# A four-layer graph network without its filler matmuls in two stages

## The chip, the cores and the metric

The kernel runs on one core of one Trainium2 chip. The core has a matmul engine (TensorE, PE in the rows), a vector engine (DVE), an activation engine (ACT), a general engine (GpSimd, POOL) and a queue processor (SyncE, SP). Each runs its own instruction stream and waits for the others by semaphores. The metric is the time of one execution on the device in microseconds (us), the median of several runs.

## The reference, cut to what matters

3125 nodes and 53125 edges with 128 features each. Four graph layers, each as `x = x + layer(relu(layernorm(x)))`:

```python
h = jnp.maximum(_layernorm(x, axis=-1), 0.0)
x = x + L0(h)   # edge features summed to both ends, then a two-layer network
h = jnp.maximum(_layernorm(x, axis=-1), 0.0)
x = x + L1(h)   # edge features summed to the destination, then a two-layer network
h = jnp.maximum(_layernorm(x, axis=-1), 0.0)
x = x + L2(h)   # two graph convolutions with degree normalization
h = jnp.maximum(_layernorm(x, axis=-1), 0.0)
# L3: a network over each edge, its mean at the destination, a network over the nodes
m_in = jnp.concatenate([h[row], h[col], edge_attr], axis=-1)
messages = jax.nn.relu(m_in @ msg_w1 + msg_b1) @ msg_w2 + msg_b2
summed = jax.ops.segment_sum(messages, col, num_segments=num_nodes)
x = x + update(h, summed / counts)
```

The edges are sorted by destination. The filler matmuls that the change is about compute nothing that any of this reads.

## The kernel before

Nodes stand in 25 blocks of 128, edges in 416 tiles of 128, two tiles make a pair (208 pairs), and two pairs make a group (104 groups). Five stages follow each other, each a block of instruction streams of its own that begins when all engines have ended the one before:

- loading and setting up, to about 20 us;
- the scatter stage `place_and_count`, 20 to 566 us;
- sums over blocks, the first two layers and the convolution layer, to about 929 us;
- the last edge pass `sum_window_messages`, whose node tables are made from 912 us on, to 1461 us;
- the node network of the last layer and the store, to 1483 us.

**The scatter stage** sorts the edge features by source block into a table in HBM and at the same time counts edges between blocks and sums features by destination. SP loads the edge rows of a group (ring of 8). For each group PE computes a rank (`rank`: L885, four L876, L889): the place of every edge in its source block, from one-hot blocks (L812, by DVE) and the running bases (L777, by ACT). DVE takes the own rank of each edge (L818, L823, L827) and POOL scatters the rows with four indirect transfers (L753), one for a tile. For each pair DVE makes two wide one-hots (L805), ACT a low one-hot (L770, L773), and PE multiplies them: four wide products (L905, 384 and 216 columns), the features by destination (four L911, f32) and the counts (two L914). DVE adds the result into the tables (`collect`: L837, L839), two pairs behind. The order on each engine is that of the code, written out pair by pair without a loop. Before the even pair of group g PE computes the rank of group g + 1; at the even pair DVE waits for that rank, marks the blocks of group g + 2 (L812), collects, and goes on to the one-hots of the odd pair. Rings: 3 result banks, 4 pairs of one-hots.

Ahead of each pair `place_and_count` calls `stream_ones` (L380): matmuls of a 128x128 tile of ones with 512 columns of ones, into a bank of PSUM (`IDLE_BANK`) that nobody reads. It is three of them before most pairs (`WARM_PAIR`), and 16 before every 32nd (`WARM_UP`).

**The last edge pass** takes one pair of tiles per step. POOL gathers two tiles of projected source rows (L2119, ring of 16), waiting only for the sum that read the buffer 16 steps before. SP loads the edge features and a window of destination projections. PE turns the edge features (`turn_rows`, L2239), multiplies them (`product`, L2263 and L2264, two steps behind) and sums finished messages by destination (`total`, L2250, eight steps behind); ACT copies the turned rows (L2191) and does the relu (L2198); DVE adds product and gathered rows (L2150), makes one-hots (L2132, L2140) and adds the sums into the result (L2159). Each step of `turn_rows` begins with four streams of ones (`WARM_SLOT`), into the bank that the turned rows overwrite right after. 16 more stand once ahead of the first step.

Other stages stream ones as well: 83 matmuls in all, at the beginning of seven pieces of work.

Of the kernel before, what the change touches and what calls it, by code (L numbers as in the profile page):

```python
# [43 lines left out]
BANK = 512  # L44
# [25 lines left out]
PRING = 3  # L70
# [4 lines left out]
HOTB = 4  # L75
WINB = 8
WARM_UP = 16
WARM_SLOT = 4
WARM_PAIR = 3
WARM_SHORT = 12  # L80
LAST_BANK = 7
WARM_EVERY = 32


class Signal:
# [59 lines left out]
def build(nc, x, src, dst, ea, l0, l1, l2, l3, out):  # L145
    ctx = ExitStack()
    with ctx:
# [13 lines left out]
        def on(register):  # L161

            def wrap(f):
                @register
                def _(eng):
                    if Signal.path != FAST:
                        f(eng)
                    else:
                        with eng.If(eng.value_load(flags[0:1, Signal.path:Signal.path + 1], min_val=0, max_val=1)):
                            f(eng)  # L170
            return wrap
# [205 lines left out]
        def stream_ones(pe, bank, times):  # L377

            for _ in range(times):
                pe.matmul(acc[:, bank * BANK:(bank + 1) * BANK].rearrange("p (a n) -> p a n", n=P), ones_b[:, :],  # L380
                          ones_b[:, :].rearrange("p (a n) -> p a n", a=1).broadcast_to([P, BANK // P, P]), start=True, stop=True)
# [318 lines left out]
        def place_and_count():  # L700
# [7 lines left out]
            def at_bank(i):  # L708
                return i % PRING * 2 * BANK

            R_AT = PRING * 2 * BANK
            IDLE_BANK = 2 * PRING + 1
            RANKS = KC * NK

            def row_group(g):
                q = g % ROWG
                return h_rows[:, q, :, :] if q < HROWS else more_rows[:, q - HROWS, :, :]

            with nc.Block(no_gpsimd_drain=True) as block:
                @on(block.sync)  # L720
                def _(sp):
                    for g in range(GROUPS):
                        q, e = g % ROWG, g * KC * P
                        if g >= ROWG:
                            sp.wait_ge(pair_done.h, pair_done.at((g + 1 - ROWG) * PG))
                            sp.wait_ge(scattered[q].h, scattered[q].at(SC * (g // ROWG)))
                        if g < GROUPS - 1:
                            sp.dma_start(row_group(g)[:, :, 0:D], ea[e:e + KC * P, :].rearrange("(c p) f -> p c f", p=P)).then_inc(row_in[q].h, 16)
                        else:
                            sp.dma_start(row_group(g)[:, 0:KC - 1, 0:D], ea[e:(EC - 1) * P, :].rearrange("(c p) f -> p c f", p=P)).then_inc(row_in[q].h, 16)  # L730
                            sp.dma_start(row_group(g)[0:ELAST, KC - 1, 0:D], ea[(EC - 1) * P:E, :]).then_inc(row_in[q].h, 16)
                        if g == ROWG:
                            load_rest(sp)
                        if g == 6 * ROWG:
                            sp.wait_ge(vec.h, vec.at(1))
                            sp.dma_start(x_nm[:, 0:NB - 1, :], x[0:(NB - 1) * P, :].rearrange("(b p) f -> p b f", p=P)).then_inc(loaded.h, 16)
                            sp.dma_start(x_nm[0:NLAST, NB - 1, :], x[(NB - 1) * P:N, :]).then_inc(loaded.h, 16)
                    sp.wait_ge(loaded.h, loaded.at(16 * 23))
                    for q in range(ROWG):
                        sp.wait_ge(scattered[q].h, scattered[q].at(SC * GROUPS // ROWG))  # L740
# [132 lines left out]
                @on(block.tensor)  # L873
                def _(pe):
                    def shared(h, j, t0, t1):
                        return pe.matmul(acc[:, R_AT + t0 * NK:R_AT + t1 * NK].rearrange("p (t k) -> p t k", k=NK), ones_b[:, :],  # L876
                                         block_hot[:, h, j:j + 1, :].broadcast_to([P, t1 - t0, NK]), start=False, stop=False)

                    def rank(g):

                        pe.wait_ge(blocks_hot.h, blocks_hot.at(g + 1))
                        if g >= 1:
                            pe.wait_ge(based.h, based.at(g))
                        h = g % 2
                        pe.matmul(acc[:, R_AT:R_AT + RANKS + NK].rearrange("p (t k) -> p t k", k=NK), ones[0:1, 0:P],  # L885
                                  bases[:, h:h + 1, :].broadcast_to([1, KC + 1, NK]), start=True, stop=False)
                        for j in range(KC):
                            shared(h, j, j + 1, KC + 1)
                        pe.matmul(acc[:, R_AT:R_AT + RANKS], lower_b[:, :], block_hot[:, h, :, :].rearrange("p t k -> p (t k)"), start=False, stop=True)                          .then_inc(ranked.h, 1)  # L889

                    rank(0)
                    for i in range(PAIRS):
                        g, q, c = i // PG, i // PG % ROWG, i % PG * 2
                        stream_ones(pe, IDLE_BANK, WARM_UP if i % WARM_EVERY == 0 else WARM_PAIR)
                        if c == 0 and g + 1 < GROUPS:
                            rank(g + 1)
                        pe.wait_ge(hots_made.h, hots_made.at(i + 1))
                        pe.wait_ge(lows_made.h, lows_made.at(i + 1))
                        if i >= PRING:

                            pe.wait_ge(taken.h, taken.at(i + 1 - PRING))
                        o, h, v, o2 = at_bank(i), i % HOTB * 2, i % WINB * 2, at_bank(i) + NB * WS
                        for to, b0, b1 in ((o, 0, HBLOCKS), (o + BANK, HBLOCKS, NB)):
                            for j in range(2):
                                pe.matmul(acc[:, to:to + (b1 - b0) * WS].rearrange("p (b w) -> p b w", w=WS)[:, :, 0:W],  # L905
                                          low_hot[:, h + j, :], wide_hot[:, h + j, b0 * W:b1 * W].rearrange("p (b w) -> p b w", w=W),
                                          start=j == 0, stop=j == 1)
                        if c == 0:
                            pe.wait_ge(row_in[q].h, row_in[q].at(16 * (g // ROWG + 1) + 16 * (g == GROUPS - 1)))
                        for j in range(2):  # L910
                            pe.matmul(acc[:, o2:o2 + W], row_group(g)[:, c + j, 0:D], win_hot[:, v + j, :], start=j == 0, stop=j == 1)  # L911
                        for j in range(2):

                            last = pe.matmul(acc[:, o2 + W:o2 + 2 * W], ones_b[:, :],  # L914
                                             win_hot[:, v + j, :].bitcast(BF16).rearrange("p (w k) -> p w k", k=2)[:, :, 1:2],
                                             start=j == 0, stop=j == 1)
                        last.then_inc(pair_done.h, 1)
# [9 lines left out]
            vec.passed(2)  # L927

        place_and_count()


# [1061 lines left out]
        def sum_window_messages():  # L1993
# [19 lines left out]
            T_AT, M_AT, S_AT = 0, 2 * BANK, (2 + MR) * BANK  # L2013
# [15 lines left out]
            def is_first(it, i):  # L2029
                return isinstance(it, int) and it == 0 and i < 0  # L2030
# [24 lines left out]
            with nc.Block(no_gpsimd_drain=True) as block:  # L2055
# [174 lines left out]
                def _(pe):  # L2230
                    def turn_rows(it, i, ends_here, j):
                        if j == 0:
                            pe.wait_ge(slot_loaded[i].h, slot_loaded[i].at(32 + 16 * (ends_here and i == RING - 1)) + it * 32)
                            if not is_first(it, i - 2):

                                pe.wait_ge(turn_out.h, turn_out.at(i - 1) + it * RING)
                            stream_ones(pe, T_AT // BANK + i % 2, WARM_SLOT)
                        o = T_AT + i % 2 * BANK + j * P
                        last = pe.transpose(acc[:, o:o + P], rows[:, i, j, :], ident[:, :])  # L2239
                        if j == G - 1:  # L2240
                            last.then_inc(turn.h, 1)
# [54 lines left out]
                    pe.wait_ge(u_out.h, u_out.at(BANKS))  # L2296
                    stream_ones(pe, T_AT // BANK, WARM_UP)
                    steps_of(pe, (turn_rows, 0), (total, 8), (product, 2), parts=[{"j": j} for j in range(G)])
            for s in (turn, turn_out, made, plus, cut, summed, wins_ready, collected):
                s.passed(PAIRS)  # L2300
# [280 lines left out]
```

## Time and profile before

| | us |
|---|---|
| median of 3 runs | 1486.12 (1485.76 to 1487.62) |
| the profiled execution: its time | 1485.27 |
| its span, first to last instruction | 1483.4 |
| PE busy (share of the span) | 1268.3 (85%) |
| DVE busy | 865.9 (58%) |
| POOL busy | 801.6 (54%) |
| ACT busy | 560.1 (38%) |
| streams of ones (L380), 1630 of them: busy | 437.8 |
| mean granted clock of PE over the span | 0.971 |

The profile is one execution, with the start and length of every instruction. Busy time counts an instruction from its start to its end, and PE overlaps its matmuls, so that the length of one is longer than the time from one to the next. "PEld" is PE's loading of weights, which runs beside its matmuls. The granted clock is a share of 2.4 GHz and has two levels, 1.00 and 0.50. Where a row of the order of time ends in brackets, they hold how long the engine stood idle before it, and what ended that; "issue" means that the profile shows nothing that the engine waited for.

### The profile page before, as it was taken

The numbers are of one execution on the slowest core, as the hardware profiler recorded it, in microseconds if no ns is written. First come the engines' busy times: TensorE is split into PE (matmuls) and PEld (weight loads), VectorE is DVE, ScalarE is ACT, GpSimd is POOL, SyncE is SP. The second block draws the span as 40 slices with busy tenths as digits, with TensorE's granted clock in tenths as the row PEclk, the third lists the DMA queues.
The fourth block names the chain that finished last, engine by engine and source line by source line (L and its number), as shares of the span: only waits on it lengthen the run. The fifth ranks groups of instructions, "written<-read, shape, count | busy, mean of one in ns | idle before, by whom it ended". The sixth has DMA issues, their size and how long they took to land. (4 is left out here: it accounts for less than half of the span.)

```text
span 1483.4 us, 32741 instructions
## 1 busy us (share of the span) xinstructions
PE 1268.3 (85%) x9684; PEld 908.6 (61%) x9685; DVE 865.9 (58%) x2748; ACT 560.1 (38%) x1460; POOL 801.6 (54%) x844
## 2 busy tenths in 40 slices
PE   4888888888888887887989998899988988888885
PEld 2555554554555556886449997377765766666664
DVE  4877778787877875765556437344444444434334
ACT  7444544444545447930223103233322222222221
POOL 3777777677777771000000000777777777777771
PEclk9999999999999999999999999799999999999997
DMA  7433334333333325874500001745556555555522
GB/s 243 116 105 100 106 106 146 99 103 102 102 110 103 101 65 183 237 244 141 46 1 2 2 2 44 206 131 157 157 152 154 159 153 139 142 139 141 142 75 57
DMA packets 198442, 174.72 MB, mean 118 GB/s; under 512 B 48660, under 2 KB 171014, under 8 KB 198182
## 3 DMA queue, kind: packets, MB, share of 16 engines
q1 hardware_dynamic: 171688, 118.36, 29.6%
q0 software_dynamic: 26624, 54.79, 12.7%
q8 instruction: 62, 1.02, 0.3%
q14 instruction: 68, 0.56, 0.1%
HBM read 134.89 MB, written 38.16 MB: 117 GB/s over the span
## 5 line engine op out<-in xcount | busy, mean ns | idle before, releaser
L2119 POOL DMA_INDIRECT between<-p_table,src_g x416 | 396.1, 952 | 492.3 <-DMA p_table<-n_nm 365.8
L380 PE MATMUL acc<-ones_b 128*128 128x512 bf16 x1630 | 437.8, 391 | 26.7 <-PEq L1379 7.1
L753 POOL DMA_INDIRECT rows_by_block<-h_t,mean_bc x312 | 300.3, 962 | 122.5 <-issue 77.1
L380 PEld LDWEIGHTS acc<-ones_b 128*128 128x128 bf16 x1630 | 147.4, 100 | 134.7 <-issue 43.1
L905 PE MATMUL acc<-n_nm 128*128 128x384 bf16 (+1 forms) x832 | 140.9, 291 | 90.3 <-DVE n_nm L805 89.8
L2191 ACT ACTIVATE between<-acc 128x256 f32<-128x256 f32 x208 | 79.7, 383 | 357.5 <-PE acc L2239 351.4
L837 DVE TENSOR_TENSOR between<-between,acc 128x600 f32 x208 | 161.4, 776 | 60.1 <-issue 53.4
L2150 DVE TENSOR_TENSOR between<-acc,between 128x256 f32<-128x256 f32 x208 | 87.8, 422 | 169.7 <-DMA between<-p_table,src_g 107.3
L2264 PE MATMUL acc<-w_msg,between 128*128 128x128 f32 x832 | 184.0, 303 | 0.0
L2250 PEld LDWEIGHTS acc<-between 128*128 128x128 f32 x832 | 128.9, 197 | 85.2 <-issue 60.7
L2250 PE MATMUL acc<-between 128*128 128x24 f32 x832 | 133.9, 242 | 52.4 <-DVE agg_sum L2159 51.5
L905 PEld LDWEIGHTS acc<-n_nm 128*128 128x128 bf16 x832 | 65.8, 97 | 168.5 <-DVE n_nm L805 140.7
L805 DVE TENSOR_SCALAR n_nm<-iota_w,agg_sum 128x600 bf16<-128x600 f16 x416 | 153.5, 410 | 0.0
L770 ACT ACTIVATE away<-iota_b,agg_sum 128x128 bf16<-128x128 bf16 x416 | 140.8, 385 | 0.0
L2264 PEld LDWEIGHTS acc<-w_msg,between 128*128 128x128 f32 x832 | 125.8, 191 | 0.1
L777 ACT ACTIVATE bases<-acc 1x26 f32<-1x26 f32 x104 | 18.9, 182 | 274.2 <-DVE agg_sum L818 274.2
L1158 PE MATMUL acc<-n_nm,h_t 128*128 128x128 f32 x882 | 108.5, 280 | 11.5 <-DVE n_nm L1108 11.2
L753 POOL DMA_INDIRECT rows_by_block<-agg_sum,mean_bc x104 | 99.6, 958 | 32.5 <-issue 25.5
L2239 PE MATMUL acc<-ident,between 128*128 128x128 f32 x416 | 114.7, 277 | 0.0
L1158 PEld LDWEIGHTS acc<-n_nm,h_t 128*128 128x128 f32 x882 | 101.9, 191 | 18.2 <-DVE n_nm L1108 17.4
L773 ACT ACTIVATE n_nm<-away,ones 128x256 bf16<-128x256 bf16 x208 | 105.6, 508 | 6.8
L2159 DVE TENSOR_TENSOR agg_sum<-agg_sum,acc 128x24 f32 x208 | 37.5, 180 | 120.4 <-issue 62.0
(195 smaller groups left out, 1936.4 us busy)
## 6 DMA issues: line engine op xcount, KB each, us to landing
h_t<-rows_by_block SPq DMA_DIRECT2D x73, 387.0 KB, 3.7
between<-in_edge_attr SPq DMA_DIRECT2D x207, 128.0 KB
h_t<-in_edge_attr SPq DMA_DIRECT2D x78, 256.0 KB, 3.1
between<-in_dst SPq DMA_DIRECT2D x51, 288.0 KB
between<-p_table,src_g POOLq DMA_INDIRECT x416
agg_sum<-in_edge_attr SPq DMA_DIRECT2D x25, 256.0 KB
rows_by_block<-h_t,mean_bc POOLq DMA_INDIRECT x312
rows_by_block<-x_nm SPq DMA_DIRECT2D x1, 4644.0 KB, 15.5
```

The costliest lines, as they stand in the source:

```text
L380: pe.matmul(acc[:, bank * BANK:(bank + 1) * BANK].rearrange("p (a n) -> p a n", n=P), ones_b[:, :], ones_b[:, :].rearrange("p (a n) -> p a ...
L753: pool.indirect_dma_start(rows_by_block, bass.IndirectOffsetOnAxis(ap=place_in_table[:, t:t + 1], axis=0), row_group(g)[:, j, :], None).th ...
L770: act.activation(away[:, h + j, :], iota_b[:, :], ACT.Abs, scale=-1.0, bias=lo_s[:, 2 * i + j:2 * i + j + 1])\
L773: act.activation(low_hot[:, h:h + 2, :], away[:, h:h + 2, :], ACT.Relu, scale=-1.0, bias=ones[:, 0:1]).then_inc(lows_made.h, 1)
L805: ins = dve.tensor_scalar(wide_hot[:, i % HOTB * 2 + j, :], iota_w[:, :], key_w[:, t:t + 1], None, ALU.is_equal)
L837: dve.tensor_tensor(between[:, :, bass.ds(first, W)], between[:, :, bass.ds(first, W)], acc[:, o:o + NB * WS].rearrange("p (b w) -> p b w" ...
L905: pe.matmul(acc[:, to:to + (b1 - b0) * WS].rearrange("p (b w) -> p b w", w=WS)[:, :, 0:W], low_hot[:, h + j, :], wide_hot[:, h + j, b0 * W ...
L1158: last = pe.matmul(acc[:, o:o + P], rows_in_block[:, q, j, 0:D], hot_in_block[:, q, j, :], start=is_first and j == 0, stop=is_last and j = ...
L2119: pool.indirect_dma_start(got[:, q, j * D:(j + 1) * D], None, p_table, bass.IndirectOffsetOnAxis(ap=src_g[:, n * G + j:n * G + j + 1], axi ...
L2239: last = pe.transpose(acc[:, o:o + P], rows[:, i, j, :], ident[:, :])
L2250: last = pe.matmul(acc[:, o:o + W], relued[:, i % MR, j, :], onehot[:, i * G + j, :], start=j == 0, stop=j == G - 1)
L2264: last = pe.matmul(acc[:, o:o + P], turned[:, i % MR, j * P:(j + 1) * P], w_msg[:, 2, :], start=False, stop=True)
```

## The change

The call of `stream_ones` goes from the loop over pairs of the scatter stage, and the one from `turn_rows` of the last edge pass, with the constants that only they used. The 16 streams ahead of the first step of the last edge pass, and all those of the other stages, stay. No other instruction, wait or transfer is touched.

```diff
-WARM_SLOT = 4
 WARM_PAIR = 3
...
-WARM_EVERY = 32
...
             R_AT = PRING * 2 * BANK
-            IDLE_BANK = 2 * PRING + 1
             RANKS = KC * NK
...
                         g, q, c = i // PG, i // PG % ROWG, i % PG * 2
-                        stream_ones(pe, IDLE_BANK, WARM_UP if i % WARM_EVERY == 0 else WARM_PAIR)
                         if c == 0 and g + 1 < GROUPS:
                             rank(g + 1)
...
                                 pe.wait_ge(turn_out.h, turn_out.at(i - 1) + it * RING)
-                            stream_ones(pe, T_AT // BANK + i % 2, WARM_SLOT)
                         o = T_AT + i % 2 * BANK + j * P
                         last = pe.transpose(acc[:, o:o + P], rows[:, i, j, :], ident[:, :])
```

## Rows read from the trace of the kernel before

**Rows 1.** Windows: busy time of each engine in the middle of both stages.

```profile
core 0: us, PE busy (x) PEld busy (x) DVE busy (x) ACT busy (x) POOL busy (x), PEclk, DMA share, GB/s
100.00:500.00 400.00, 331.27 (x2617) 204.42 (x2616) 308.92 (x969) 190.26 (x620) 296.79 (x310) 1.00 0.37 107
1000.00:1400.00 400.00, 360.02 (x2682) 270.26 (x2682) 168.68 (x542) 115.37 (x336) 302.74 (x320) 0.98 0.55 149
```

**Rows 2.** Windows of the streams of ones alone: PE busy, PEld busy, clock.

```profile
100.00:500.00 400.00, 139.20 (x530) 39.84 (x530) 1.00 0.37 107
1000.00:1400.00 400.00, 174.95 (x670) 66.67 (x671) 0.98 0.55 149
```

**Rows 3.** Order of time, one group of the scatter stage: start, us, engine, what.

```profile
304.65 0.21 PE L889 MATMUL acc<-agg_sum,lower_b 128*128 128x104 bf16 x1
...
304.76 0.95 POOL L753 DMA_INDIRECT rows_by_block<-h_t,mean_bc  x1 [0.31 <-ACT h_t L763]
...
307.43 0.68 PE L905 MATMUL acc<-n_nm 128*128 128x384 bf16 x4 [0.94 <-DVE n_nm L805]
...
307.95 0.54 PE L911 MATMUL acc<-agg_sum 128*128 128x24 f32 x4
...
308.39 0.81 PE L380 MATMUL acc<-ones_b 128*128 128x512 bf16 x3
...
309.12 0.48 PE L885 MATMUL acc<-bases,ones 1*128 1x130 f32 x2
...
309.69 0.21 PE L889 MATMUL acc<-agg_sum,lower_b 128*128 128x104 bf16 x1
...
309.81 0.96 POOL L753 DMA_INDIRECT rows_by_block<-agg_sum,mean_bc  x1 [0.30 <-ACT h_t L763]
```

**Rows 4.** Order of time, POOL, after a burst of 16 streams.

```profile
114.74 0.95 POOL L753 DMA_INDIRECT rows_by_block<-h_t,mean_bc  x1 [1.92 <-ACT h_t L763]
```

**Rows 5.** Order of time, PE, a few groups after the same burst.

```profile
124.55 0.21 PE L889 MATMUL acc<-agg_sum,lower_b 128*128 128x104 bf16 x1
...
127.12 0.69 PE L905 MATMUL acc<-n_nm 128*128 128x384 bf16 x4 [0.72 <-DVE n_nm L805]
```

**Rows 6.** Order of time, PE, the scatter stage's first rank and first streams.

```profile
20.95 0.80 PE L885 MATMUL acc<-bases,ones 1*128 1x130 f32 x2 [10.78 <-DVE agg_sum L812]
...
21.92 0.25 PE L889 MATMUL acc<-agg_sum,lower_b 128*128 128x104 bf16 x1
21.97 2.33 PE L380 MATMUL acc<-ones_b 128*128 128x512 bf16 x5
```

**Rows 7.** Order of time, PE, the last rank and the next block's first matmuls.

```profile
552.64 0.21 PE L889 MATMUL acc<-agg_sum,lower_b 128*128 128x104 bf16 x1
...
565.73 1.01 PE L380 MATMUL acc<-ones_b 128*128 128x512 bf16 x2 [6.53 <-PEq L719]
```

**Rows 8.** Groups of instructions, POOL, last edge pass: busy us, mean ns, idle before.

```profile
L2119 POOL DMA_INDIRECT between<-p_table,src_g x416 | 396.1, 952 | 492.3 <-DMA p_table<-n_nm 365.8 <-issue 119.8 <-DVE between L2150 6.7
```

**Rows 9.** Order of time, PE, first step and one full step of the edge pass.

```profile
955.26 1.89 PE L380 MATMUL acc<-ones_b 128*128 128x512 bf16 x4 [4.00 <-DMA between<-q_table]
...
971.17 0.27 PE L2239 MATMUL acc<-ident,between 128*128 128x128 f32 x1
...
972.33 1.03 PE L380 MATMUL acc<-ones_b 128*128 128x512 bf16 x4
```

**Rows 10.** One line, the streams of ones: lengths in ns (shortest, median, longest), first and last.

```profile
L380 PE MATMUL acc<-ones_b x1630: 376/379/634, 22.0 to 1465.4; 128*128 128x512 bf16 x182
```

**Rows 11.** Windows around the end of the last edge pass, columns as in rows 1.

```profile
1444.00:1448.00 4.00, 1.82 (x17) 1.69 (x18) 0.96 (x4) 1.05 (x4) 3.08 (x4) 1.00 0.22 60
1448.00:1468.00 20.00, 9.79 (x36) 7.35 (x35) 4.27 (x14) 1.25 (x3) 3.23 (x4) 0.51 0.09 19
```

**Rows 12.** Order of time, weight loads, the end of the last edge pass.

```profile
1456.09 3.49 PEld L2250 LDWEIGHTS acc<-between 128*128 128x128 f32 x16 [2.74 <-ACT between L2198]
```

**Rows 13.** Order of time, POOL, the first gather of the last edge pass.

```profile
929.57 1.30 POOL L2119 DMA_INDIRECT between<-p_table,src_g  x1 [365.75 <-DMA p_table<-n_nm]
```

## The prediction

> **What bounds the kernel now.** I read the windows by stage first, for the busy time of each engine and the granted clock; then the timeline of one group in each of the two stages that the change touches; then the few places where TensorE (PE) runs at its lower clock.
>
> In the middle of the scatter stage PE is busy 331 of 400 us, the vector engine (DVE) 309, GpSimd (POOL) 297, and the granted clock is 1.00, the 2.4 GHz level [rows 1]. The streams of ones make up 139 of PE's 331 us [rows 2], so PE's own work is about 192 us, under half of the stretch. No engine is full, so the bound has to be read from the order of time. One group of 512 edges takes 5.05 us by two independent measures. POOL issues four scatters of 0.96 us with 0.30 us between them: from 304.76 to 309.81 [rows 3]. And PE and DVE pass work to each other in a closed loop. Call R the end of a rank (end of L889). DVE waits for R, marks the next blocks, collects a pair, and makes the wide one-hots for the odd pair; PE starts that pair at S. From R = 304.86 to S = 307.43 is 2.57 us. PE then runs the odd pair, the three streams and the next rank, which ends at 309.90: S to R is 2.47 us. The sum is 5.04 us [rows 3]. The even pair runs while DVE works, and PE waits 0.94 us after it and its streams.
>
> Which of the two leads shows after a burst of 16 streams (every 32nd pair): POOL stands idle 1.92 us before its next group [rows 4], and right after it R to S takes only 2.36 us [rows 5], so a loop that POOL does not hold back runs at 2.36 + 2.47 = 4.83 us. In steady state POOL sets the pace, the loop has some 0.2 us to spare, and the bursts are what POOL cannot make up. The last rank ends at 552.85, the first at 22.17: 530.7 us for 103 intervals, 5.15 us each [rows 6, 7].
>
> In the last edge pass POOL is the bound without doubt: 416 gathers of 0.95 us, and nothing between them but issue time of 0.30 us (6.7 us of its idle time after the start are put down to DVE, over all 416) [rows 8]. Two gathers per pair make 2.50 us per pair. PE's own part of a pair at the high clock is the 1.16 us from 971.17 to 972.33 [rows 9]; the four streams add 0.86.
>
> **What the change removes.** In the scatter stage 7 x 16 + 201 x 3 = 715 streams, in the edge pass 208 x 4 = 832: 1547 of the 1630 [rows 10]. Nothing is added and nothing changes places; no wait goes or comes, and no DMA. What it does has two parts.
>
> First, PE gets time back. At the high clock a stream takes 0.215 us, three take 0.65 us [rows 3]. Of the two sets in a group only the one after the odd pair lies on the loop; the other lies in PE's 0.94 us wait and is free to remove. The loop would shrink from 4.83 to about 4.2 us, below POOL's 5.05. So at an unchanged clock the gain is the stalls after bursts alone: 103 x 5.05 = 520 us for 531, and some 4 us at the start, where the first burst stands before pair 0. In the edge pass the removal gains nothing, since POOL does not wait for PE.
>
> Second, the clock. The stage begins at the low level: the first five streams take 2.33 us [rows 6], that is (2.33 - 0.63) / 4 = 0.425 us each, with the 0.63 and 0.38 us lengths of one stream from [rows 10], against 0.215 later. It rose under a run of back-to-back streams. At the end of the edge pass the trace shows the same PE work with its last streams gone: PE is busy 1.82 of 4 us, with the clock still at 1.00, and in the 20 us after that the clock is 0.51, the 1.2 GHz level [rows 11]. Without streams the scatter stage has PE's own work in the same sort of pieces, a pair or a rank and then a wait, and never anything dense to bring the clock up from the low level at which it starts. I take it that PE stays at 1.2 GHz through the whole scatter stage, and through nearly all of the edge pass.
>
> Now the loop at the low clock. R to S is DVE's work and does not depend on PE's clock: 2.36 us unhindered [rows 5], 2.57 beside a saturated POOL [rows 3]; I take 2.47. S to R, piece by piece:
> - The four wide products (L905) take 307.95 - 307.43 = 0.52 us [rows 3]. They are columns streaming past, so they scale as the streams do, 0.425 / 0.215: 1.03 us.
> - The four L911 and two L914 take 308.39 - 307.95 = 0.44 us. They are 24 columns each behind 128x128 f32 weights, so loads set their pace. At the low clock 16 such loads come in 3.49 us [rows 12], 0.21 each: 4 x 0.21 = 0.83 us with L914 overlapped.
> - From the last product to the rank: 0.09 us now (309.12 - 308.39 - 3 x 0.215), 0.09 to 0.2 then; 0.15.
> - The rank at the low clock is in the trace, as the first one: 20.95 to 21.92 + 0.25, 1.22 us [rows 6].
>
> The sum is 3.23 us, and the loop 2.47 + 3.23 = 5.70 us. That is above POOL's 5.05, so the loop takes over as the bound and POOL waits 0.65 us per group. The other waits have room: the even pair, 1.85 us at the low clock, still ends before S; the base of the next rank comes from DVE's work right after S, before PE asks for it. The low end of the bounds is 2.36 + 3.1 = 5.46; the high end doubles all 1.82 us of PE's part: 2.57 + 3.65 = 6.2.
>
> One rule speaks against this term. [Rows 12] show 0.21 us per f32 weight load at the low clock, while all of L911 and L914 takes 0.44 us at the high one, at most 0.11 per load. The Trainium skill, "TensorE: Matmul & The Clock Gate", section "LDWEIGHTS (loading the stationary operand)", gives a load's time by its columns over 1.2 alone, the same at either clock. By it L911 would stay at 0.44 us, the loop would be 5.3 us and the total about 1495; the trace disagrees, and I go by the trace.
>
> The stage: 103 x 5.70 = 587 us for 530.7, less 4 us at the start, less about 2 us at the end (now the next block's PE starts 12.9 us after the last rank [rows 7], held by POOL's backlog of one group; with POOL waiting each group it is about 11). Together +50 us. Every 0.1 us in the loop is 10 us in the total; the loop at which nothing changes is (530.7 + 6) / 103 = 5.21 us.
>
> The edge pass: doubling all of PE's 1.16 us gives 2.32 us per pair, under POOL's 2.50. PE starts its steps 25.7 us after POOL starts gathering [rows 9, 13] and makes up 0.18 us per pair, 37 us over 208 pairs; so it catches up before the end, and the 16 buffers that POOL gathers into (16 x 2.50 = 40 us) cover it meanwhile. What comes after the last gather runs at 0.51 already [rows 11]. I count 0 here. The cover is thin: 0.18 us per pair. The stages between begin after a pause either way and keep their own streams: 0.
>
> Total: the profiled execution took 1485.3 us (the median of the three runs, 1486.1, is 0.8 above it), and 1485.3 + 50 = 1535 us.
>
> **The rivals.**
> - *The clock stays high in the scatter stage* on PE's own work. For it: between bursts PE waits around 1 us at a time, and the clock never falls in this stage now. Against: the low start [rows 6] and the fall once the streams end [rows 11]. Then POOL's 5.05 us is the bound: -10.5 - 4 = -15, 1470 us. This ends faster; it decides as soon as the loop stays below 5.21 us.
> - *The clock goes back and forth.* The mean loop is then a mix of 5.70 and about 4.3, and it crosses 5.21 when about one group in three runs at the high level; beyond that POOL is the bound again and the time is 1470 to 1485, below it 1485 to 1520. For it: in the edge pass the clock is 0.98 on the mean, not 1.00, even with streams [rows 1], so it does move. Against: at the low level a group has its PE work spread over a longer time, not a shorter one. The Trainium skill, same page, section "A second HAM failure mode: psum-queue depth-cycling", tells of short idles between groups of matmuls that make the clock alternate; whether they do here the windows of the new trace will show.
> - *The clock falls but the loop hardly grows*, because loads and rank overlap better than I sum them: loop 5.1 to 5.35, 1480 to 1500 us.
> - *The edge pass becomes PE-bound too*: with 2.6 us per pair instead of 2.32 (the waits that stand between PE's pieces cost 0.3 us), its 208 pairs end some 40 us later on top: 1575 us.
>
> **How the numbers follow.** The forecast (low clock, scatter stage bound by its loop at 5.4 to 6.0, edge pass unchanged: 1505 to 1566) 0.75; the edge pass PE-bound as well 0.08, with a small excess more likely than the full 40 us; the loop hardly grows 0.08; the clock alternates 0.05; it stays high 0.04. The range 1500 to 1570 holds nearly all of the first, and half of the second. A change below 0.2% (3 us) is about what a measurement of this kernel cannot tell from none. Faster by more: the fourth and fifth cases less a little, 0.08. Same: a small part of the third and fourth, 0.04. Slower: 0.88.
>
> **What would show it.** In the new trace the granted clock of the scatter stage should be near 0.5 from start to end, R to S unchanged at 2.36 to 2.57 us, S to R near 3.2, and POOL should show a wait of about 0.65 us before every fourth scatter. In the edge pass POOL should show nothing but its 0.30 us, at a clock mostly near 0.5, and 2.50 us per pair. A clock near 1.00 in the scatter stage would refute the whole; a loop of 5.05 at a low clock, my pieces of S to R; a POOL that waits in the edge pass, the 2.32 us.

## The result: slower, by less than the forecast

The changed kernel takes 1516.9 us (median of 8 runs, 1513.8 to 1519.1), the kernel before 1486.9 (8 runs beside it): a ratio of 1.0199, with a 95% interval of 1.0185 to 1.0212. That is 30 us more where +50 was forecast, inside the range of 1500 to 1570. The profiled execution of the changed kernel took 1518.1 us with a span of 1516.2, 32.8 us over the span before. Lines moved up a little: L901, L907, L910, L882 and L886 of the changed kernel are L905, L911, L914, L885 and L889 before, L750 is L753, L760 is L763, L2115 is L2119.

The page's parts that changed, of the kernel after:

```profile
span 1516.2 us, 29647 instructions
...
PE 1339.9 (88%) x8137; PEld 1134.2 (75%) x8138; DVE 847.6 (56%) x2748; ACT 560.5 (37%) x1460; POOL 806.6 (53%) x844
...
PEclk9999999999999999999999999875555555555556
...
L901 PE MATMUL acc<-n_nm 128*128 128x384 bf16 (+1 forms) x832 | 247.7, 453 | 64.8 <-DVE n_nm L802 64.8
```

PE issues 1547 matmuls fewer and is busy longer. The clock row holds a trap. It shows the upper level for all of the scatter stage, yet the wide products, L901, last 453 ns on the mean, and 291 before. In this trace the first record of the clock comes only after the scatter stage, and a stretch ahead of the first record is printed as 9 (1.00 in windows). The lengths show the level: one of these products (of the four of a pair two have 384 columns and two 216) took at most 337 ns before and takes at least 384 after. An experiment below, whose records begin early, confirms it. Shortest, median and longest of the 832 in ns, before and after:

```profile
L905 PE MATMUL acc<-n_nm x832: 254/289/337, 27.6 to 558.5; 128*128 128x384 bf16 x84, 128*128 128x216 bf16 x83
L901 PE MATMUL acc<-n_nm x832: 384/434/528, 24.0 to 589.2; 128*128 128x384 bf16 x84, 128*128 128x216 bf16 x83
```

One group in order of time, PE, after (answers to [rows 3]):

```profile
308.46 0.25 PE L886 MATMUL acc<-agg_sum,lower_b 128*128 128x104 bf16 x1
...
311.07 1.18 PE L901 MATMUL acc<-n_nm 128*128 128x384 bf16 x4 [0.61 <-DVE n_nm L802]
312.05 0.92 PE L907 MATMUL acc<-agg_sum,h_t 128*128 128x24 f32 x4
312.79 0.22 PE L910 MATMUL acc<-agg_sum,ones_b 128*128 128x24 bf16 x2
312.94 0.80 PE L882 MATMUL acc<-bases,ones 1*128 1x130 f32 x2
313.68 0.40 PE L873 MATMUL acc<-agg_sum,ones_b 128*128 128x104 bf16 x4
313.92 0.25 PE L886 MATMUL acc<-agg_sum,lower_b 128*128 128x104 bf16 x1
```

R, the end of the rank, is 308.71, S, the start of the odd pair, is 311.07, the next R is 314.17: 2.36 + 3.10 = 5.46 us for a group, where [rows 3] had 5.04. From the first rank to the last the mean is 5.45 us (before: 5.15, [rows 6, 7]), by these two rows: (583.26 - 22.18) / 103.

```profile
21.93 0.25 PE L886 MATMUL acc<-agg_sum,lower_b 128*128 128x104 bf16 x1
...
583.01 0.25 PE L886 MATMUL acc<-agg_sum,lower_b 128*128 128x104 bf16 x1
...
595.18 5.12 PE L378 MATMUL acc<-ones_b 128*128 128x512 bf16 x14 [4.86 <-PEq L716]
```

POOL now waits, in the same sort of rows, after. Eight scatters, two groups, pass between the two waits of 1.01 us, which end when ScalarE has written the keys into the rows (L760):

```profile
286.58 0.96 POOL L750 DMA_INDIRECT rows_by_block<-h_t,mean_bc  x1 [1.01 <-ACT h_t L760]
287.84 0.96 POOL L750 DMA_INDIRECT rows_by_block<-h_t,mean_bc  x1 [0.30 <-issue]
...
297.49 0.96 POOL L750 DMA_INDIRECT rows_by_block<-h_t,mean_bc  x1 [1.01 <-ACT h_t L760]
...
960.47 0.98 POOL L2115 DMA_INDIRECT between<-p_table,src_g  x1 [367.21 <-DMA p_table<-n_nm]
```

The groups of POOL's instructions close the account. First the scatters before:

```profile
L753 POOL DMA_INDIRECT rows_by_block<-h_t,mean_bc x312 | 300.3, 962 | 122.5 <-issue 77.1 <-ACT h_t L763 34.8 <-ACT agg_sum L763 5.8
L753 POOL DMA_INDIRECT rows_by_block<-agg_sum,mean_bc x104 | 99.6, 958 | 32.5 <-issue 25.5 <-ACT h_t L763 5.5 <-DVE mean_bc L827 1.5
```

and scatters and gathers after (the gathers answer to [rows 8]):

```profile
L2115 POOL DMA_INDIRECT between<-p_table,src_g x416 | 398.2, 957 | 493.8 <-DMA p_table<-n_nm 367.2 <-issue 119.3 <-DVE between L2146 7.3
L750 POOL DMA_INDIRECT rows_by_block<-h_t,mean_bc x312 | 302.0, 968 | 139.7 <-issue 78.2 <-ACT h_t L760 44.9 <-ACT agg_sum L760 15.1
L750 POOL DMA_INDIRECT rows_by_block<-agg_sum,mean_bc x104 | 100.7, 968 | 41.9 <-issue 25.8 <-ACT h_t L760 14.2 <-DVE mean_bc L824 1.9
```

In the scatter stage idle time grew from 155.0 to 181.6 us (+26.6) and the calls by 2.8: +29.4. From the last scatter to the first gather it is 367.2 us for 365.8 (+1.4). The gathers took 398.2 us for 396.1 (+2.1), with the same issue time between them. That is the whole 32.8 us, within rounding, and nine tenths of it lie in the scatter stage. The 367.2 us of the stages between are not the same in every execution: the traces of the runs below show 365.4 to 370.1.

Windows after (answer to [rows 1], with their columns):

```profile
100.00:500.00 400.00, 353.12 (x1970) 273.69 (x1967) 279.99 (x913) 178.79 (x582) 282.05 (x292) 1.00 0.34 101
1000.00:1400.00 400.00, 372.01 (x1986) 359.86 (x1986) 165.35 (x536) 113.96 (x331) 303.00 (x319) 0.51 0.54 148
```

In the scatter stage POOL starts 292 scatters in 400 us, 310 before. In the edge pass the clock is 0.51, PE is busy 372 of 400 us without any stream, and POOL's 319 gathers are the 320 of before.

### The profile page after: what moved, and what is told of

Same layout as the page of the kernel before. It is cut to its first block and busy times, and to the rows that moved or that the text cites. A ratio compares the mean times of both kernels' runs of the same rounds, so it can differ in the third digit from the quotient of the medians.

```text
span 1516.2 us, 29647 instructions
## 1 busy us (share of the span) xinstructions
PE 1339.9 (88%) x8137; PEld 1134.2 (75%) x8138; DVE 847.6 (56%) x2748; ACT 560.5 (37%) x1460; POOL 806.6 (53%) x844
## 5 line engine op out<-in xcount | busy, mean ns | idle before, releaser
L2115 POOL DMA_INDIRECT between<-p_table,src_g x416 | 398.2, 957 | 493.8 <-DMA p_table<-n_nm 367.2
L750 POOL DMA_INDIRECT rows_by_block<-h_t,mean_bc x312 | 302.0, 968 | 139.7 <-issue 78.2
L901 PE MATMUL acc<-n_nm 128*128 128x384 bf16 (+1 forms) x832 | 247.7, 453 | 64.8 <-DVE n_nm L802 64.8
L2259 PE MATMUL acc<-w_msg,between 128*128 128x128 f32 x832 | 301.1, 464 | 0.0
L2245 PEld LDWEIGHTS acc<-between 128*128 128x128 f32 x832 | 220.9, 326 | 50.1 <-issue 27.1
L2245 PE MATMUL acc<-between 128*128 128x24 f32 x832 | 195.1, 323 | 34.3 <-DVE agg_sum L2155 33.8
L2259 PEld LDWEIGHTS acc<-w_msg,between 128*128 128x128 f32 x832 | 209.9, 311 | 0.4
L901 PEld LDWEIGHTS acc<-n_nm 128*128 128x128 bf16 x832 | 96.1, 134 | 145.0 <-DVE n_nm L802 74.6
L2234 PE MATMUL acc<-ident,between 128*128 128x128 f32 x416 | 171.7, 414 | 8.0 <-DMA between<-q_table 7.8
L907 PEld LDWEIGHTS acc<-agg_sum,h_t 128*128 128x128 f32 x624 | 152.3, 334 | 4.6
L907 PE MATMUL acc<-agg_sum,h_t 128*128 128x24 f32 x624 | 143.6, 361 | 0.0
L750 POOL DMA_INDIRECT rows_by_block<-agg_sum,mean_bc x104 | 100.7, 968 | 41.9 <-issue 25.8
L1154 PE MATMUL acc<-n_nm,h_t 128*128 128x128 f32 x882 | 110.2, 282 | 12.8 <-DVE n_nm L1104 11.9
L2258 PEld LDWEIGHTS acc<-between 72*128 72x128 bf16 x416 | 116.6, 280 | 0.0
L2258 PE MATMUL acc<-between 72*128 72x128 bf16 x416 | 115.6, 278 | 0.0
```

What stands on the lines that cost most here:

```text
L750: pool.indirect_dma_start(rows_by_block, bass.IndirectOffsetOnAxis(ap=place_in_table[:, t:t + 1], axis=0), row_group(g)[:, j, :], None).th ...
L1154: last = pe.matmul(acc[:, o:o + P], rows_in_block[:, q, j, 0:D], hot_in_block[:, q, j, :], start=is_first and j == 0, stop=is_last and j = ...
L2115: pool.indirect_dma_start(got[:, q, j * D:(j + 1) * D], None, p_table, bass.IndirectOffsetOnAxis(ap=src_g[:, n * G + j:n * G + j + 1], axi ...
L2245: last = pe.matmul(acc[:, o:o + W], relued[:, i % MR, j, :], onehot[:, i * G + j, :], start=j == 0, stop=j == G - 1)
L2258: pe.matmul(acc[:, o:o + P], win_turned[:, i, j * P:(j + 1) * P], q_win[:, i, :], start=True, stop=False)
L2259: last = pe.matmul(acc[:, o:o + P], turned[:, i % MR, j * P:(j + 1) * P], w_msg[:, 2, :], start=False, stop=True)
```

## The experiments

### Where the 30 us lie: one stage at a time

The theory: they all lie in the scatter stage, and POOL covers the low clock in the edge pass. Against the kernel before, the first run takes out only this line,

```diff
-                        stream_ones(pe, IDLE_BANK, WARM_UP if i % WARM_EVERY == 0 else WARM_PAIR)
```

> The streams are left out in the scatter stage alone; the last edge pass keeps its four per step. Theory (the whole loss lies in the scatter stage, whose loop is 5.45 us at the low clock): last rank some 30 us later than before, total 1516 (1513 to 1519), the same as the changed kernel. Rival (part of the loss comes from the edge pass at the low clock): 1490 to 1510.

and the second only this one:

```diff
-                            stream_ones(pe, T_AT // BANK + i % 2, WARM_SLOT)
```

> The streams are left out in the last edge pass alone; the scatter stage keeps all of its own. Theory (POOL sets the edge pass at 2.50 us per pair at either clock): 1486, within 3 us of the kernel before, with the granted clock near 0.5 in the pass. Rival (the pass pays for the low clock): 1490 to 1510. Together with the run without the scatter stage's streams the two differences should add up to the whole, 30 us.

Measured: 1516.1 us for the first, ratio 1.0175 (1.0158 to 1.0192), and 1488.4 for the second beside 1488.5 for the kernel before, ratio 1.0000 (0.9987 to 1.0012). Both theories held within the noise. The scatter stage accounts for 27.6 of the 30 us, and the interval of its ratio overlaps that of the whole change only at its upper end (1.0185 to 1.0192), so that 2 or 3 us may lie elsewhere. The 832 streams of the edge pass cost and gain nothing that can be told from zero, within 2 us. Windows of the edge pass in the second run, an early stretch and a later one:

```profile
1000.00:1100.00 100.00, 100.00 (x543) 100.00 (x543) 44.88 (x147) 31.01 (x90) 75.92 (x80) 0.50 0.57 154
...
1200.00:1300.00 100.00, 91.17 (x476) 86.87 (x475) 40.40 (x130) 26.95 (x79) 75.66 (x80) 0.50 0.54 143
```

At the low clock PE first works without a pause, catching up with POOL, and then falls back to 91%, while POOL goes at 80 or 81 gathers in 100 us throughout. That is the catching up that the prediction counted on. PE needs 2.22 us per pair while it doesn't wait, from the start of one transpose to that of the next but one (a pair has two), and the prediction had 2.32; PE in order of time:

```profile
1150.65 0.42 PE L2238 MATMUL acc<-ident,between 128*128 128x128 f32 x1
...
1152.87 0.42 PE L2238 MATMUL acc<-ident,between 128*128 128x128 f32 x1
```

### Does PE's own work hold a clock that is up?

Only the burst of 16 before pair 0 stays in the scatter stage:

```diff
-                        stream_ones(pe, IDLE_BANK, WARM_UP if i % WARM_EVERY == 0 else WARM_PAIR)
+                        if i == 0:
+                            stream_ones(pe, IDLE_BANK, WARM_UP)
```

> In the scatter stage only the 16 streams before pair 0 stay, none after it; the edge pass keeps its four. This asks whether PE's own work, once the clock has risen, holds it. Theory (own work in pieces with waits between does not hold it): the wide products (L905 in the kernel before) go from 0.16 to 0.32 us apart soon after the start, loop 5.45, total 1516. Rival (a clock that is up stays up on PE's own work, and only the low start cost the changed kernel its 30 us): loop bound by POOL at 5.05, total 1470 to 1475.

Measured: 1518.2 us, ratio 1.0186 (1.0169 to 1.0203). The rival, that only the low start did the harm, is out. The page's clock row of this run:

```profile
PEclk9555555555555555999999999889999999999996
```

A window in the middle of the stage:

```profile
100.00:500.00 400.00, 353.57 (x1971) 273.96 (x1969) 279.52 (x912) 179.53 (x584) 280.74 (x292) 0.50 0.34 101
```

And the place where the clock falls, PE in order of time (L906 are the wide products here):

```profile
31.41 0.67 PE L906 MATMUL acc<-n_nm 128*128 128x384 bf16 x4
...
34.32 1.18 PE L906 MATMUL acc<-n_nm 128*128 128x384 bf16 x4 [1.82 <-DVE n_nm L805]
```

The burst brought the clock up; four wide products took 0.67 us. PE then waited 1.82 us for DVE, the next four took 1.18, and the level stayed there to the end of the stage. The window is also the proof for the changed kernel: it has PE busy 353.57 us to 353.12, and the same 292 scatters, with the clock on record at 0.50.

### Does this loop set the pace?

The changed kernel with work added on the stretch from S to R, which writes the same result again:

```diff
-                        for j in range(2):
-                            pe.matmul(acc[:, o2:o2 + W], row_group(g)[:, c + j, 0:D], win_hot[:, v + j, :], start=j == 0, stop=j == 1)
+                        for _ in range(1 + i % 2):
+                            for j in range(2):
+                                pe.matmul(acc[:, o2:o2 + W], row_group(g)[:, c + j, 0:D], win_hot[:, v + j, :], start=j == 0, stop=j == 1)
```

> The changed kernel, with the two f32 products of edge rows (L907 there) run twice in every odd pair, which writes the same result again. At the low clock that is two more weight loads of 0.21 us, 0.42 us, on the stretch from S (start of the odd pair) to R (end of the rank). Theory (this loop sets the pace of the stage): R to R 5.45 + 0.42 = 5.87 us, 103 x 0.42 = 43 us, total 1560. Rival (something else sets 5.45 us, and S to R has room): 1517 to 1530.

Measured: 1612.6 us, 96 over the changed kernel, ratio 1.0827 (1.0809 to 1.0845) to the kernel before. More than twice the 43 us expected, and the expectation's count was wrong: two products of f32 run as four instructions with four loads (x4 for one set of L907 in the rows above, as [rows 3] show too). PE in order of time (L908 are these products here):

```profile
306.48 0.25 PE L886 MATMUL acc<-agg_sum,lower_b 128*128 128x104 bf16 x1
...
308.26 0.22 PE L911 MATMUL acc<-agg_sum,ones_b 128*128 128x24 bf16 x2
309.09 1.18 PE L901 MATMUL acc<-n_nm 128*128 128x384 bf16 x4 [0.60 <-DVE n_nm L802]
310.06 1.77 PE L908 MATMUL acc<-agg_sum,h_t 128*128 128x24 f32 x8
311.67 0.22 PE L911 MATMUL acc<-agg_sum,ones_b 128*128 128x24 bf16 x2
...
312.79 0.25 PE L886 MATMUL acc<-agg_sum,lower_b 128*128 128x104 bf16 x1
```

Eight instructions take 1.61 us (310.06 to 311.67) where four took 0.74: 0.87 more, 0.22 each. S to R is 313.04 - 309.09 = 3.95, R to S here still 309.09 - 306.73 = 2.36. 103 x 0.87 = 90 us. The rest of the 96 comes from R to S, which in much of the stage is 2.36 in one group and 2.68 in the next, so that the interval goes between 6.3 and 6.6 us; the runs don't say why. What is put on this loop at the low clock comes out of the total in full: it sets the pace.

### Open the loop and leave the clock low

If the order of the work, not PE's speed as such, makes the loss, then the same work in another order must not show it. The rank is issued ahead of the odd pair, in PE's wait, and DVE's mark of a group's blocks waits only for the last reader of its buffer:

```diff
-                            dve.wait_ge(ranked.h, ranked.at(g))
+                            dve.wait_ge(ranked.h, ranked.at(g - 1))
...
-                        if c == 0 and g + 1 < GROUPS:
+                        if i % PG == 1 and g + 1 < GROUPS:
                             rank(g + 1)
```

In the changed kernel, without streams:

> The changed kernel, no streams, with the rank issued ahead of the odd pair instead of ahead of the even one, so that it falls into PE's wait for DVE and S to R to S is no closed loop any more; DVE's mark of a group's blocks waits for the rank before the last, the last reader of its buffer, instead of the last. The work is the same, and the clock should stay low. Theory (the loop through the rank sets 5.45 us at the low clock, not PE's own 4.85 us of work): POOL's 5.05 us, 103 x 0.4 = 41 us less than the changed kernel, 1476 (1472 to 1490). Rival (PE at the low clock is simply too slow for the stage, order or not): 1505 to 1516.

Measured: 1479.7 us, ratio 0.9948 (0.9931 to 0.9965) to the kernel before. A window of this run:

```profile
100.00:500.00 400.00, 394.45 (x2217) 307.39 (x2216) 306.98 (x1028) 204.17 (x657) 304.63 (x313) 1.00 0.38 108
```

Its groups of POOL's instructions:

```profile
L750 POOL DMA_INDIRECT rows_by_block<-h_t,mean_bc x312 | 304.0, 974 | 109.6 <-issue 88.1 <-ACT h_t L760 18.2 <-DVE mean_bc L824 3.4
```

And PE in order of time, one group:

```profile
304.65 0.80 PE L882 MATMUL acc<-bases,ones 1*128 1x130 f32 x2
...
307.61 1.16 PE L901 MATMUL acc<-n_nm 128*128 128x384 bf16 x4
...
309.46 0.80 PE L882 MATMUL acc<-bases,ones 1*128 1x130 f32 x2
```

Four wide products take 1.16 us, so PE is at 1.2 GHz (the window's 1.00 again stands ahead of the first record). It is busy 394 of 400 us, a group takes it 304.65 to 309.46 = 4.81 us, POOL's own pace is the bound, and its idle time in that line is 109.6 us where the changed kernel has 139.7; after its first scatter POOL never waits more than 0.34 us. The low clock was never too slow for the stage; only the closed loop was. This kernel is faster than both, with no stream in either stage; what it has over the kernel before is about what the later bursts cost there, as the run with one burst shows below.

The same two lines moved in the kernel before, with all its streams:

> The same two lines moved in the kernel before, with all its streams. PE's work and streams are then 331 of 400 us, nothing closes a loop, and after a burst PE can make up. Theory: POOL's 5.05 us throughout, 1472 to 1478, the same as without streams once the loop is open. Rival (the bursts stall POOL as before): 1484 to 1488.

Measured: 1483.2 us, ratio 0.9971 (0.9959 to 0.9982), between the two answers. The rival's reason is out: from 60 to 560 us POOL never waits more than 0.3 us, so the later bursts no longer stall it. The spans of the two traces differ by 3.4 us. They are 2.1 us apart already at the end of the last scatter (558.8 and 556.7 us), as POOL waits 2.35 us once, at 31.9 us, soon after the burst before pair 0; the stages up to the first gather add 1.8. Once the loop is open the streams gain nothing: the run without them was the lower.

### Streams that stand off the loop, and bursts left out

In the kernel before, streams ahead of odd pairs alone, after the first burst:

```diff
-                        stream_ones(pe, IDLE_BANK, WARM_UP if i % WARM_EVERY == 0 else WARM_PAIR)
+                        if i == 0 or i % 2 == 1:
+                            stream_ones(pe, IDLE_BANK, WARM_UP if i == 0 else WARM_PAIR)
```

> The kernel before with the 16 streams before pair 0, and after it 3 streams ahead of odd pairs alone, where PE waits for DVE anyway; the three ahead of each rank, which lie on the loop of DVE and PE, are gone, and so are the later bursts. Theory (half the streams still hold the clock at its upper level): POOL's 5.05 us is the bound, 1472 to 1478. Rival (they don't hold it, and at the lower level three streams of 0.42 us outlast PE's wait of 0.6 to 0.9 us by about 0.5): some 5.9 us per group, 1560.

and the six later bursts cut to 3:

```diff
-                        stream_ones(pe, IDLE_BANK, WARM_UP if i % WARM_EVERY == 0 else WARM_PAIR)
+                        stream_ones(pe, IDLE_BANK, WARM_UP if i == 0 else WARM_PAIR)
```

> The kernel before with the 16 streams before pair 0 only; every other pair keeps 3, also where 16 stood. Theory (three per pair hold the clock, and the six later bursts only stall POOL by 1.9 us or so each): 10 us less, 1474 to 1480, rank to rank 5.05 us throughout. Rival (the bursts are what brings the clock back): low stretches with 5.9 us or more per group, total over 1490.

Measured: 1478.8 us, ratio 0.9938 (0.9918 to 0.9959), and 1480.7 us, ratio 0.9947 (0.9929 to 0.9964). Both lie just above the ranges of their theories (to 1478 and 1480 us); the kernel before took 1488.2 us beside them, 2 us more than the 1486.1 of the first table. The second confirms that the bursts only cost: 7.5 us less beside the kernel before, 10 expected. In its trace the last scatter ends 9.5 us earlier (554.35 for 563.81 us), and the stages up to the first gather take 370.1 us for 365.8. The first gained as expected, but not in the way that was expected. Its windows:

```profile
100.00:200.00 100.00, 81.20 (x668) 54.98 (x669) 85.22 (x280) 54.12 (x176) 75.93 (x79) 0.98 0.36 106
...
400.00:500.00 100.00, 84.81 (x613) 57.97 (x612) 78.03 (x252) 49.28 (x159) 75.70 (x80) 0.84 0.37 106
```

The clock goes up and down, 0.84 on the mean late in the stage, and POOL still issues its 79 or 80 scatters. Between low stretches PE gets ahead at 4.4 us per group (from one L885 to the next, in the same run):

```profile
301.12 0.46 PE L885 MATMUL acc<-bases,ones 1*128 1x130 f32 x2 [0.18 <-ACT bases L777]
...
305.51 0.46 PE L885 MATMUL acc<-bases,ones 1*128 1x130 f32 x2 [0.18 <-ACT bases L777]
```

That is the mixed case of the prediction's rivals, in another kernel. The Trainium skill, "TensorE: Matmul & The Clock Gate", section "A second HAM failure mode: psum-queue depth-cycling", describes such a clock under short idles between groups of matmuls; the windows agree that it alternates.

### How thin is the cover in the edge pass?

The kernel before without the edge pass's streams, and with one transpose of each pair done twice, which writes the same again:

```diff
-                            stream_ones(pe, T_AT // BANK + i % 2, WARM_SLOT)
...
-                        last = pe.transpose(acc[:, o:o + P], rows[:, i, j, :], ident[:, :])
+                        for _ in range(2 - j):
+                            last = pe.transpose(acc[:, o:o + P], rows[:, i, j, :], ident[:, :])
```

> The kernel before without the streams of the last edge pass, and there the first of the two transposes of each step (L2238 of the run without those streams) is done twice, which writes the same again. It asks how thin the cover of the edge pass is. At the low clock one more transpose of f32 is 0.21 to 0.34 us, PE's part of a pair 2.32 + 0.21 = 2.53 to 2.66 us, above POOL's 2.50. Theory (PE becomes the bound and stays at the low clock): PE, which starts 25.7 us after POOL, can't catch up, 25.7 + 208 x 2.53 to 2.66 against 522.6: 30 to 56 us more, 1515 to 1545. Rival (a PE that no longer waits gets the upper clock back, and POOL stays the bound): 1486 to 1495.

Measured: 1486.5 us, ratio 0.9999 (0.9987 to 1.0010). The theory fell; the time was the rival's. A window of this run:

```profile
1100.00:1200.00 100.00, 87.51 (x531) 83.29 (x530) 41.15 (x131) 27.94 (x82) 75.61 (x81) 0.64 0.58 154
```

With more to do PE was busy less (87.5 us; without the extra transpose 95.3 in the same stretch), as the clock now went up and down. The rival's reason isn't confirmed: in the run without the extra transpose PE worked 100.00 of 100 us without a wait, and the clock stayed at 0.50 (the window of 1000 to 1100 above). What in one more transpose brings it up was not told apart.

## Why the prediction was right, and where its sizes were off

- **The clock stays low through the scatter stage**: right. The changed kernel's own trace can't show it by its clock column, and there the sign that the prediction named ("near 0.5 from start to end") misleads; by that column alone the whole would have looked refuted. The lengths show it, and the run with the first burst alone shows it on record.
- **The loop takes over as the bound**: right, and shown from both sides, by lengthening it (+96 us) and by opening it at the same clock (1479.7 us).
- **R to S, 2.47 us**: mis-sized. It measured 2.36 (2.39 on the mean of all groups). I took the middle between 2.36 unhindered and 2.57 beside a saturated POOL, but a loop that leads is not held back by POOL, so by my own argument only the unhindered row applied. 0.11 x 103 = 11 us.
- **S to R, 3.23 us**: mis-sized by 0.13; it measured 3.10, the low bound. The rank measured 1.23 for 1.22. The wide products took 0.98 for 1.03, and from the first L907 to the rank 0.89 for 0.83 + 0.15. 0.13 x 103 = 13 us. The two terms are 24 of the 26 us by which the sum's 103 x 5.70 = 587 us exceeds the 561.1 that passed from the first rank to the last. Both legs came in at the low bounds that the prediction wrote down (2.36 and 3.1, together 5.46), so that the loop lies at the lowest edge of the 5.4 to 6.0 that it counted on.
- **The weight loads** take longer at the low clock: right. Four f32 loads, PEld in order of time after, 0.98 us, and 0.53 before (second fence):

```profile
311.87 0.98 PEld L907 LDWEIGHTS acc<-agg_sum,h_t 128*128 128x128 f32 x4
```

```profile
307.86 0.53 PEld L911 LDWEIGHTS acc<-agg_sum 128*128 128x128 f32 x4
```

  The trace disagrees with the weighed rule, one time for a load at either level (the Trainium skill, "TensorE: Matmul & The Clock Gate", section "LDWEIGHTS (loading the stationary operand)"), and the measurement decides. The total of 1495 worked out by it is 22 us below the 1516.9, my 1535 is 18 above.
- **Start and end**: -4 and -2 forecast. The end measured about -1: from the last rank to the next block's streams it is 11.9 us (583.26 to 595.18), 12.9 before. At the start the first two intervals took 1.84 and 4.78 us, 4.3 us less than two steady ones, as forecast. Most of that came back in groups that were longer than 5.46, up to 5.81: steady groups alone would give 562.4 us, and 561.1 passed.
- **POOL waits 0.65 us per group**: right in kind, smaller in size with the loop, and once in two groups, 0.71 us over the usual 0.30.
- **The edge pass, 0**: right. The run with its streams alone removed shows 1.0000; PE's 2.32 us per pair measured 2.22. "The cover is thin" was right as arithmetic, and its consequence didn't come when PE was given more work.
- **The rivals**: high clock, 1470: out. Alternating: out in this kernel, seen with half of the streams. The loop hardly grows: its 5.35 us were close to the 5.45 measured, 0.10 from it where the forecast's 5.70 was 0.25 away. Edge pass bound by PE: out.

## What to carry to other kernels

What keeps a clock up is worth only what the faster engine brings on the path that sets the end: the streams were worth 30 us in a closed loop, nothing in a stage bound by POOL, and nothing once the loop was opened by issuing the rank in PE's wait. So look for the loop first: 4.81 us of work per group in an open order at 1.2 GHz (1479.7 us) did as well as the closed loop at 2.4 GHz without its later bursts (1480.7). When a bound changes hands, take the other legs of the loop at their unhindered length, not at one that the old bound had stretched.

## Not expected of the hardware and its records

- A trace can start without a record of the clock, and the granted clock then reads 1.00 until the first one, here through the whole scatter stage at 1.2 GHz. Compare the length of one known instruction (0.98 us for four wide products here, 0.52 in [rows 3]).
- PE busy for 100.00 of 100 us, with the f32 loads and products of the edge pass, stayed at 0.50; one more transpose per pair made the clock alternate, 0.64.
- POOL's scatter calls are not of one length: 962 ns on the mean before, 974 where PE ran ahead with the loop open. Over 416 calls that is 5 us, and the runs don't say why.
